# Attention on raw inputs: K and V projections replaced by a transformed query and a projection after the sum

## What was changed

Scores are computed as Q' K-input: Q' = (x Wk) for the core's own rows is computed once (`emit_qprime`, two halves of 1024 rows), and the keys are the input itself. The probabilities are multiplied with the input, not with V, and the sum is projected with Wv in the epilogue: there each query tile is scaled to bf16, transposed by TensorE, copied by ScalarE and multiplied with Wv. The input is now loaded twice for each key tile: transposed (`xfm`, into two alternating buffers) and row by row (`xraw`, one buffer, once the last product with the previous tile is done). The FFN has three weight buffers in place of four, and the bank `Fs` makes room for `PTE`. The mask's index table becomes float16, and four unused scale vectors go.

```diff
+    es_wt = ExitStack()
+    sbuf("WTv", [128, DC * 1024], BF16, es_wt)
     es_a = ExitStack()
-    sbuf("Q", [128, DC * QPC], BF16, es_a)
-    sbuf("WT", [128, DC * 2 * D], BF16, es_a)
-    sbuf("K", [128, DC * 1024], BF16, es_a)
-    sbuf("V", [128, DC * 1024], BF16, es_a)
-    sbuf("xkbf", [128, DC * 1024], BF16, es_a)
+    sbuf("QP", [128, DC * QPC], BF16, es_a)
+    sbuf("xk0", [128, DC * 1024], BF16, es_a)
+    sbuf("XT", [128, DC * 1024], BF16, es_a)
     sbuf("P0", [128, 1024], BF16, es_a)
     sbuf("P1", [128, 1024], BF16, es_a)
     sbuf("PT0", [128, 1024], BF16, es_a)
     sbuf("PT1", [128, 1024], BF16, es_a)
+    es_q = ExitStack()
+    sbuf("Q", [128, DC * 1024], BF16, es_q)
+    sbuf("WK", [128, DC * D], BF16, es_q)
...
     for ic in range(DC):
         dma("gpsimd", (lambda e, ic=ic: e.dma_start(
-            out=sb["WT"][:, ic * 2 * D:(ic + 1) * 2 * D],
-            in_=dt["wattT"][ic * 128:(ic + 1) * 128, :])), "g_wt")
+            out=sb["WTv"][:, ic * 1024:(ic + 1) * 1024],
+            in_=dt["wattT"][ic * 128:(ic + 1) * 128, D:2 * D])), "g_wt")
     G_WT = dcnt["g_wt"]
-
+    for dc in range(DC):
+        dma("gpsimd", (lambda e, dc=dc: e.dma_start(
+            out=sb["WK"][:, dc * D:(dc + 1) * D],
+            in_=dt["wattK"][dc * 128:(dc + 1) * 128, :])), "g_wk")
+    G_WK = dcnt["g_wk"]
     for ic in range(DC):
         dma("gpsimd", (lambda e, ic=ic: e.dma_start(
-            out=sb["Q"][:, ic * QPC:(ic + 1) * QPC],
-            in_=dt["xq"][ic * 128:(ic + 1) * 128, :])), "g_q")
+            out=sb["Q"][:, ic * 1024:(ic + 1) * 1024],
+            in_=dt["xq"][ic * 128:(ic + 1) * 128, 0:1024])), "g_q")
     G_Q = dcnt["g_q"]
...
     def xk_load_cast(kt, first):
         nonlocal xk_cast_done
+        buf = "xk%d" % (kt % 2)
         for ic in range(DC):
             wts = []
             if ic == 0 and not first:
-                wts.append(("ts", last_kv_mm))
-            xk_cast_done = dma("gpsimd", (lambda e, ic=ic, kt=kt: e.dma_start(
-                out=sb["xkbf"][:, ic * 1024:(ic + 1) * 1024],
+                wts.append(("ts", xk_war[kt % 2]))
+            if ic == 0 and kt == 1:
+                wts.append(("ts", qp_last_mm))
+            xk_cast_done = dma("gpsimd", (lambda e, ic=ic, kt=kt, buf=buf: e.dma_start(
+                out=sb[buf][:, ic * 1024:(ic + 1) * 1024],
                 in_=dt["xfm"][ic * 128:(ic + 1) * 128, kt * 1024:(kt + 1) * 1024])),
                 "g_xk", waits=wts)
 
-    def kv_tile(kt):
-        nonlocal last_kv_mm, kv_evac_last
-        pairs = ["S0", "S1", "PV"]
-        jobs = [("K", i) for i in range(DC)] + [("V", i) for i in range(DC)]
-        for j, (kind, idx) in enumerate(jobs):
-            pr = pairs[j % 3]
-            wts = [("g_xk", xk_cast_done)] + pair_free[pr]
-            if j == 0:
-                wts += [("g_wt", G_WT)]
-            lastmm = 0
-            for ns in range(2):
+    def xt_load_cast(kt, first):
+        nonlocal xt_cast_done
+        for kc in range(DC):
+            wts = []
+            if kc == 0 and not first:
+                wts.append(("ts", last_pv_mm))
+            xt_cast_done = dma("gpsimd", (lambda e, kc=kc, kt=kt: e.dma_start(
+                out=sb["XT"][:, kc * 1024:(kc + 1) * 1024],
+                in_=dt["xraw"][kt * 1024 + kc * 128: kt * 1024 + (kc + 1) * 128, :])),
+                "g_xt", waits=wts)
+
+    def emit_qprime():
+        pairs = ["S0", "S1"]
+        ev = 0
+        g_q_half = G_Q
+        for half in range(QPC // 1024):
+            if half > 0:
+                last_mm_prev = cnt["ts"]
                 for ic in range(DC):
-                    if kind == "K":
-                        fn = (lambda e, pr=pr, ns=ns, ic=ic, dk=idx: e.matmul(
-                            ps[pr][:, ns * 512:(ns + 1) * 512],
-                            sb["WT"][:, ic * 2 * D + dk * 128: ic * 2 * D + dk * 128 + 128],
-                            sb["xkbf"][:, ic * 1024 + ns * 512: ic * 1024 + (ns + 1) * 512],
-                            start=(ic == 0), stop=(ic == DC - 1)))
-                    else:
-                        fn = (lambda e, pr=pr, ns=ns, ic=ic, kb=idx: e.matmul(
-                            ps[pr][:, ns * 512:(ns + 1) * 512],
-                            sb["xkbf"][:, ic * 1024 + kb * 128: ic * 1024 + kb * 128 + 128],
-                            sb["WT"][:, ic * 2 * D + D + ns * 512: ic * 2 * D + D + (ns + 1) * 512],
-                            start=(ic == 0), stop=(ic == DC - 1)))
-                    lastmm = comp("tensor", fn, wts)
+                    g_q_half = dma("gpsimd", (lambda e, ic=ic, half=half: e.dma_start(
+                        out=sb["Q"][:, ic * 1024:(ic + 1) * 1024],
+                        in_=dt["xq"][ic * 128:(ic + 1) * 128,
+                                     half * 1024:(half + 1) * 1024])),
+                        "g_q", waits=[("ts", last_mm_prev)] if ic == 0 else [])
+            for j in range(DC * 2):
+                ib, nt = j // 2, j % 2
+                pr = pairs[j % 2]
+                wts = list(pair_free[pr])
+                if j == 0:
+                    wts += [("g_wk", G_WK), ("g_q", g_q_half)]
+                last = 0
+                for dc in range(DC):
+                    fn = (lambda e, pr=pr, dc=dc, ib=ib, nt=nt: e.matmul(
+                        ps[pr][:, 0:512],
+                        sb["WK"][:, dc * D + ib * 128: dc * D + ib * 128 + 128],
+                        sb["Q"][:, dc * 1024 + nt * 512: dc * 1024 + (nt + 1) * 512],
+                        start=(dc == 0), stop=(dc == DC - 1)))
+                    last = comp("tensor", fn, wts)
                     wts = ()
-            last_kv_mm = lastmm
-            dst = "K" if kind == "K" else "V"
-            ev = comp("scalar", (lambda e, pr=pr, dst=dst, idx=idx: e.copy(
-                out=sb[dst][:, idx * 1024:(idx + 1) * 1024], in_=ps[pr][:, :])),
-                [("ts", lastmm)])
-            pair_free[pr] = [("ss", ev)]
-            kv_evac_last = ev
-
-    def emit_S(kt, qi):
+                ev = comp("scalar", (lambda e, pr=pr, ib=ib, nt=nt, half=half: e.copy(
+                    out=sb["QP"][:, ib * QPC + half * 1024 + nt * 512:
+                                 ib * QPC + half * 1024 + (nt + 1) * 512],
+                    in_=ps[pr][:, 0:512])), [("ts", last)])
+                pair_free[pr] = [("ss", ev)]
+        return ev
+
+    def emit_S(kt, qi, first_of_kt):
         v = vid(kt, qi)
+        buf = "xk%d" % (kt % 2)
         pr = "S0" if qi % 2 == 0 else "S1"
         wts = list(pair_free[pr])
...
-                fn = (lambda e, pr=pr, ns=ns, ic=ic, qi=qi: e.matmul(
+                fn = (lambda e, pr=pr, ns=ns, ic=ic, qi=qi, buf=buf: e.matmul(
                     ps[pr][:, ns * 512:(ns + 1) * 512],
-                    sb["Q"][:, ic * QPC + qi * 128: ic * QPC + qi * 128 + 128],
-                    sb["K"][:, ic * 1024 + ns * 512: ic * 1024 + (ns + 1) * 512],
+                    sb["QP"][:, ic * QPC + qi * 128: ic * QPC + qi * 128 + 128],
+                    sb[buf][:, ic * 1024 + ns * 512: ic * 1024 + (ns + 1) * 512],
                     start=(ic == 0), stop=(ic == DC - 1)))
...
-    def emit_PV(kt, qi):
+    def emit_PV(kt, qi, first_of_kt):
+        nonlocal last_pv_mm
...
+        if first_of_kt:
+            wts.append(("g_xt", xt_cast_done))
         last = 0
...
-                    sb["V"][:, kc * 1024 + ns * 512: kc * 1024 + (ns + 1) * 512],
+                    sb["XT"][:, kc * 1024 + ns * 512: kc * 1024 + (ns + 1) * 512],
                     start=(kc == 0), stop=(kc == DC - 1)))
                 last = comp("tensor", fn, wts)
...
     n_chunks = len(cast_chunks)
     xk_load_cast(0, first=True)
+    xt_load_cast(0, first=True)
+    QP_DONE = emit_qprime()
+    qp_last_mm = cnt["ts"]
+    es_q.close()
+    sbuf("xk1", [128, DC * 1024], BF16, es_a)
     vis_i = 0
     want_prev = 0
     for kt in range(NKT):
-        kv_tile(kt)
         if kt + 1 < NKT:
             xk_load_cast(kt + 1, first=False)
...
-                emit_S(kt, sl[k])
+                emit_S(kt, sl[k], first_of_kt=(k == 0))
...
             if 2 <= k <= nv + 1:
                 emit_PTevac(kt, sl[k - 2])
-                emit_PV(kt, sl[k - 2])
+                emit_PV(kt, sl[k - 2], first_of_kt=(k == 2))
                 emit_O(kt, sl[k - 2])
+        if kt + 1 < NKT:
+            xt_load_cast(kt + 1, first=False)
...
             out=sb["rh"][:, 0:1], in0=sb["lrun"][:, qi:qi + 1], scalar1=2.0)),
             [("vs", vL[vid(lastkt, qi)]), ("ss", ep_s), ("vs", cnt["vs"])])
         cr = comp("vector", (lambda e: e.reciprocal(
             out=sb["rh"][:, 0:1], in_=sb["rh"][:, 0:1])), [("vs", cr0)])
-        cy = comp("vector", (lambda e, qi=qi, slot=slot: e.scalar_tensor_tensor(
+        cnorm = comp("vector", (lambda e, qi=qi, par=par: e.tensor_scalar_mul(
+            out=sb["Ob%d" % par][:], in0=sb["O"][:, qi * 1024:(qi + 1) * 1024],
```

(109 more changed lines are left out.)

## The computation

```python
kv = x @ W.T                       # x: 2 x 8192 x 1024, W: 2048 x 1024
K, V = (kv[..., :d], kv[..., d:])
scores = jnp.einsum('bqd,bkd->bqk', x, K) + mask      # causal
attn = jax.nn.softmax(scores, axis=-1)
a = x + jnp.einsum('bqk,bkd->bqd', attn, V)
x = _layernorm(x + a)
h = jax.nn.silu(_tlin(x, w1_w, w1_s)) * _tlin(x, w2_w, w2_s)    # hidden size 4096
h = jax.nn.gelu(_tlin(h, h1_w, h1_s), approximate=False)
h = jax.nn.gelu(_tlin(h, h2_w, h2_s), approximate=False)
return _layernorm(x + _tlin(h, w3_w, w3_s))
```

## The kernel as it stood

| what | before |
|---|---|
| time, median of 2 runs (lowest to highest) | 4138.32 us (4059.84 to 4216.81) |
| time of the profiled execution | 3898.8 us |
| its span, slowest core (all cores) | 3897.2 us (3883.1 to 3897.2) |
| TensorE matmul busy | 3445.6 us, 88% of the span |
| VectorE busy, ScalarE busy | 599.8 us, 650.4 us |
| mean granted TensorE clock, die 0 and die 1 | 0.964, 0.965 |
| TensorE's waits for the transposed input (L261) | 214.3 us in 4 waits |

### One profiled run, no edit

How to read it: one execution, slowest core, us unless ns; L and a number is a source line. 1 busy time by engine, 2 the same in 40 slices (tenths; PEclk the granted TensorE clock), 3 DMA queues, 4 the chain that set the end, 5 groups by cost and what they waited for, 6 DMA issues and landing times.

```text
span 3897.2 us, 41239 instructions; the slowest of 8 cores (3883.1 to 3897.2 us)
## 1 busy us (share of the span) xinstructions
PE 3445.6 (88%) x15995; PEld 1567.3 (40%) x16320; DVE 599.8 (15%) x853; ACT 650.4 (17%) x942; POOL 101.5 (3%) x192
## 2 busy tenths in 40 slices
PE   2999985756997779999989999989999998999996
PEld 1444442322443334444434444434444443444442
DVE  0334250403221540000030000022000003100002
ACT  0323231212232331100021000101000001100000
POOL 1101000101000000000000000000000000000000
PEclk9999997978999889999999999999999999999998
DMA  7699999999820454444355444355444435544433
GB/s 120 75 105 109 110 107 113 110 113 116 111 48 16 136 162 151 152 151 152 105 155 175 155 149 155 107 147 171 152 153 151 153 107 154 170 155 149 154 127 104
DMA packets 132092, 507.21 MB, mean 130 GB/s; under 512 B 16192, under 2 KB 48960, under 8 KB 96320
## 3 DMA queue, kind: packets, MB, share of 16 engines
q1 hardware_dynamic: 111744, 370.33, 28.5%
q0 software_dynamic: 20160, 134.23, 27.1%
HBM read 613.55 MB, written 100.66 MB: 183 GB/s over the span
## 4 chain that ended last, share of the span: by engine, by line
PE 84%; another core or an unknown queue 5%; DVE 4%; ACT 3%; issue 2%; DMA 1%; DVEq 0%; ACTq 0%; POOLq 0%; SPq 0%
PE F L650 45%; PE PV L388 6%; PE S L293 5%; PE F L609 5%; PE F L690 4%; PE F L618 4%; PE S L261 4%; PE S L267 4%; PE PV L267 2%; PE PV L261 1%; DMA sb_wb<-w3s 1%; PE Fs L690 1%; ACT sb_P L345 1%; DVE S L311 1%
## 5 line engine op out<-in xcount | busy, mean ns | idle before, releaser
L650 PE MATMUL F<-sb_A,sb_wb 128*128 128x512 bf16 x4016 | 885.1, 380 | 23.0 <-DVE sb_A L631 12.3
L650 PE MATMUL F<-sb_Bb,sb_wb 128*128 128x512 bf16 x4012 | 880.3, 379 | 8.6 <-ACT sb_Bb L658 4.1
L650 PEld LDWEIGHTS F<-sb_A,sb_wb 128*128 128x128 bf16 x4096 | 401.6, 98 | 506.5 <-issue 26.8
L650 PEld LDWEIGHTS F<-sb_Bb,sb_wb 128*128 128x128 bf16 x4096 | 400.5, 98 | 488.3 <-issue 6.0
L261 PE MATMUL S<-sb_xkbf,sb_WT 128*128 128x512 bf16 x754 | 177.0, 392 | 215.0 <-DMA sb_xkbf<-xfm 214.3
L609 PE MATMUL F<-sb_x1f,sb_wb 128*128 128x512 bf16 x999 | 250.2, 391 | 53.9 <-DVE sb_A L631 47.0
L388 PE MATMUL PV<-sb_V,sb_PT 128*128 128x512 bf16 x1121 | 256.8, 380 | 22.9 <-DVE sb_lrun L415 11.2
L293 PE MATMUL S<-sb_K,sb_Q 128*128 128x512 bf16 x1128 | 257.5, 379 | 11.6 <-ACT sb_V L276 10.3
L618 PE MATMUL F<-sb_x1f,sb_wb 128*128 128x512 bf16 x1005 | 242.1, 381 | 1.0
L690 PE MATMUL F<-sb_wb,sb_A 128*128 128x512 bf16 x876 | 219.2, 385 | 14.2 <-DMA sb_wb<-w3s 6.0
L658 ACT ACTIVATE sb_A<-F,sb_s2h 128x512 bf16<-128x512 f32 x128 | 87.9, 687 | 800.9 <-PE F L650 782.2
(11 more groups left out here) (76 smaller groups left out, 1441.3 us busy)
## 6 DMA issues: line engine op xcount, KB each, us to landing
sb_wb<-h1s SPq DMA_DIRECT2D x128, 1024.0 KB, 4.8
sb_wb<-h2s SPq DMA_DIRECT2D x128, 1024.0 KB, 4.8
h1s<-h1tp POOLq DMA_DIRECT2D x32, 1024.0 KB, 188.8
h2s<-h2tp POOLq DMA_DIRECT2D x32, 1024.0 KB, 146.9
sb_wb<-w1s SPq DMA_DIRECT2D x128, 256.0 KB, 2.7
sb_wb<-w2s SPq DMA_DIRECT2D x128, 256.0 KB, 2.7
sb_wb<-w3s SPq DMA_DIRECT2D x256, 128.0 KB, 2.1
sb_xkbf<-xfm POOLq DMA_DIRECT2D x64, 256.0 KB, 56.5
```

Source lines behind the costliest of these rows:

```text
L650: fn = (lambda e, bk=bk, ic=ic, slot=slot, src_sb=src_sb: e.matmul(BANK[bk](), sb["wb%d" % slot][:, ic * 128:(ic + 1) * 128], sb[src_sb][: ...
```

## Forecast, written ahead of the run

The prediction took the converting DMA queue, not TensorE, to bound attention. Attention -27, epilogue +120 and w3 loads +41 us gave +134 us, about 4035 us profiled; with part of the timed runs' excess 4220 us, range 4030 to 4380 us.

## Measured

Run time went up by 6.9%.

| what | before | after |
|---|---|---|
| time, median of all runs | 3928.57 us (10 runs) | 4218.87 us (11 runs) |
| fastest run | 3897.58 us | 4166.64 us |
| ratio after to before, 95% interval | | 1.0685 [1.0619, 1.0751] |
| time of the profiled execution | 3898.8 us | 4168.66 us |
| TensorE matmul busy | 3445.6 us, 88% | 3230.4 us, 78% |

The kernel became 6.85% slower. In some executions of either kernel one die ran at a lower clock and took longer; the ratio is formed without them, so it is not the quotient of the medians, and the profiled executions (270 us apart) are undisturbed ones.

What follows compares the result with a forecast made beforehand.

Steps and rivals of the forecast that it cites:

- +134 us: Whole kernel, profiled execution: attention -27, epilogue +120 and w3 loads +41 us, so 3898.8 becomes about 4035 us.
- the saved matmuls bring almost nothing: Attention: the converting DMA queue, not TensorE, sets the pace; matmuls worth 465 us go, yet only 27 us are gained.
- Attention 27 us shorter: Attention: the queue also carries 16.8 MB row by row, runs dry near 1200 us; end at 1230 instead of 1257 us.
- Epilogue +120 us: Epilogue: serial chain through VectorE, TensorE, ScalarE, TensorE; 3.6 us products, 1 transposes, about 3 hand-overs per tile, 16 tiles.
- Three weight buffers +41 us: FFN w3 passes: three loads cycle in about 3.1 us, TensorE uses them in 2.6; about 0.16 us for each of 256.
- The strongest way to the other side: Attention: if SBUF loads run much faster than conversions, TensorE bounds it, some 200 us gained, about 4000 us; no own chance.
- Carried over to the timed runs: Whole kernel: timed runs lay 161 to 318 us above profiled; part of that excess turns about 4035 into 4220 us.

## Review

### Why the time came out on the forecast, but the sum did not

The prediction gave 4220 us, and the median is 4218.87 us; but it built this from +134 us in the profiled execution and a guess of how much longer the timed runs would be. The profiled executions lie 270 us apart, twice as much. The main cause of the slowdown is the serial epilogue, 160 of the 270 us; the w3 passes with three weight buffers are 69 us, attention is 26 us, and about 15 us lie elsewhere in the FFN. The direction and the two largest losses were named rightly; attention was put down as a gain and was a loss, and all three terms came out higher than forecast.

**That the saved matmuls bring almost nothing: right.** The change takes 2048 matmuls out of attention and puts 256 in, by the matmul rows of the kernel before (3.63 us for 16) 407 us less work. TensorE's waits for loads grew by 622.9 - 214.3 = 409 us. Conversion of the FFN's weights and the loads of attention share one queue whose engines are busy without a break from 138 to 1127 us, and a load stands behind the conversions issued before it. With seven eighths of the conversions left out, and the same program on TensorE, attention ended at 931.6 us in place of 1282.7 us. With the second copy of the input left out it ended at 1176.4 us: that copy takes back about 106 us by itself. By the Trainium skill's page "DMA: Bandwidth & Descriptors", section "SWDGE vs HWDGE vs iDMA", only DMAs issued by GpSimd can convert a type. The trace agrees as far as it goes: all converting transfers lie on the one queue of GpSimd.

**Attention 27 us shorter: wrong, 26 us longer.** The prediction priced eight row-by-row loads at 110 GB/s, 150 us in all, so that the queue would run dry near 1200 us. It let the products wait for these loads, and put the end of attention 30 us after the queue, at 1230 us. Two steps failed, in opposite directions. The loads were priced too high: with seven of them left out attention ended 106 us earlier, 15 us each and not 19, and in the changed kernel the queue's unbroken work ended near 1130 us. What comes after that was priced too low: about 150 us and not 30. The scores did the waiting, 543.4 us, and the products only 5.6 us, because the scores wait for the count of the load issued last, which is the next key tile's. Near the end that load stands behind a row-by-row load that is not issued before the last product with the tile before. These are the last two of the scores' waits (start us, us, what, idle before it):

```profile
1127.19 9.93 PE L309 MATMUL S<-sb_xk,sb_QP 128*128 128x512 bf16 x32 [71.41 <-DMA sb_xk<-xfm]
...
1212.38 10.00 PE L309 MATMUL S<-sb_xk,sb_QP 128*128 128x512 bf16 x32 [32.10 <-DMA sb_xk<-xfm]
```

The first ends with the queue's unbroken work; before the second began the queue had been empty for over 40 us. With a count for each of the two buffers, and nothing else changed, attention ended at 1224.5 us: the wait that the prediction overlooked in the diff cost 58 us. That 1224.5 us lies so near the 1230 us does not make the estimate sound, because the queue ran dry near 1135 us there too, and not near 1200 us.

**Epilogue +120 us: mechanism right, size too small; this is the main cause of the slowdown, +160 us of 270.** With the old epilogue put back, and the projection left out, the stretch between attention and h1 fell from 341.2 to 181.7 us, against 180.9 us in the kernel before, and the kernel took 4007.72 us in place of about 4167 us. The mis-sized term is the projection: 3.6 us were allowed for its 16 matmuls, the 16 pieces in the chain of waits sum to 95.4 us, 6.0 us each. The 2.4 us more, 16 times, are 38 us, the difference between 120 and 160; the 4 us allowed for transposes and hand-overs came out at (160 - 95.4) / 16 = 4.0 us. TensorE waits before each projection, and the clock granted during the 16 projections was 0.54 to 0.70 of full speed. When the steps were set apart so that other matmuls ran in between, eleven of the twelve later projections ran at 1.00 and took 3.45 us, and the stretch took 294.5 us. So 47 us of the 160 were the serial order of the twelve epilogues inside the FFN. Another 38 us are the four epilogues ahead of the FFN, which stayed serial: the first w1/w2 matmul starts 74.8 us after the end of attention, 36.6 us in the kernel before. The other 75 us are the added work of the twelve (an estimate of 41 us for the projections, at 3.45 us each) and the waits for VectorE that stayed; how these share the rest was not measured. The Trainium skill's page "TensorE: Matmul & The Clock Gate", Part 1, names two clock levels, 1.2 and 2.4 GHz, the lower one the default. The trace agrees on the two levels: the granted clock was 0.51 of full speed where TensorE waited for a key tile, 0.98 and 0.99 in the visits.

**Three weight buffers +41 us: mechanism right, the cycle too short.** Use (0.86 us) and landing (2.1 us) were added to 3.1 us for three loads; the trace shows 3.3 us, with the hand-overs between matmul, queue and matmul, which makes about 60 us in 256 loads. The passes grew by 69 us; with a fourth place for the w3 loads, in the same memory, 58 us of them went, and the kernel took 4107.51 us.

**The strongest way to the other side**, that the queue carries loads into SBUF much faster than conversions and TensorE then bounds attention, came true in its condition and not in its effect. Loads alone ran at 146 GB/s in the first 75 us (156 GB/s in the kernel before), conversions alone at 110 GB/s during the visits. But the 88 conversions write 92 MB and the loads of the key tiles 34 MB, and the queue stayed full up to 1127 us.

**Carried over to the timed runs: right by luck.** The forecast ratio was 4035 / 3898.8 = 1.035; the measured one is 1.0685. The 4220 us hold 185 us for longer timed runs, but the median of the changed kernel lies only 50 us above its profiled execution. The 135 us too many there made up for the 136 us missing in the sum.

### What to carry to other kernels

Before work is taken off an engine, look whether that engine sets the pace there: TensorE lost 407 us of attention work and gained 409 us of waiting, because a queue with other work in it was full up to 1127 us and the change put more on it. Work that moves into a serial epilogue has to be priced at what it takes between waits, at the clock granted there (6.0 us here, at 0.54 to 0.70), not at what it takes in a long row (3.45 us, at 1.00). And a wait on a running count means the load issued last, not the load wanted; where a prefetch is put in front of the use, the count has to be kept per buffer. A count per buffer, the epilogue's steps set apart and a fourth place for the w3 loads each brought 50 to 70 us here; they were not run together.

### What was not expected of the hardware

The converting queue's rate depended on what it carried, with its engines busy throughout. In the changed kernel it moved 110 GB/s during the visits, when it carried conversions within HBM alone, 118 and 120 GB/s in TensorE's waits from 281 to 407.5 us and from 519 to 632 us, when two loads of 2.1 MB into SBUF were among them, and 146 GB/s in the first 75 us, with loads into SBUF alone (156 GB/s in the kernel before). Why conversions move fewer bytes was not tested.
